# A decoder layer's cross attention: TensorE makes the next turned scores and scores before values and turning of y

### What is the reference?

```python
def _L0_xattn_ref(query, key, value, Wq, bq, Wk, bk, Wv, bv, Wo, bo):
    ...
    Q = proj(query, Wq, bq)
    K = proj(key, Wk, bk)
    V = proj(value, Wv, bv)
    scores = jnp.einsum('bhqd,bhkd->bhqk', Q, K) * sm_scale
    attn = jax.nn.softmax(scores, axis=-1)
    ctx = jnp.einsum('bhqk,bhkd->bhqd', attn, V)
    ctx = ctx.transpose(0, 2, 1, 3).reshape(B, S, D)
    out = jnp.einsum('bsd,ed->bse', ctx, Wo) + bo
    return out
...
x = x + _L0_xattn_ref(_layernorm(x, axis=-1), ctx_1024, ctx_1024, ...)
```

### What does the change do?

In `step` of cross attention's TensorE queue, the three calls for y's stages are moved behind the calls for the next turned scores and scores. The other engines' queues are not touched.

```diff
             if live:
-                if group_at(b, t, V_LAG) is not None:
-                    values_of_four(group_at(b, t, V_LAG))
-                if group_at(b, t, Z_LAG) is not None:
-                    turn_y(group_at(b, t, Z_LAG))
-                if chunk_at(b, t, BACK_LAG) is not None:
-                    turn_back(chunk_at(b, t, BACK_LAG))
                 if t % 2 and t < 15:
                     turned_scores(b, t + 1)
                     if t < 13 and not (first and t < 5):
...
                 if more and t == 15:
                     turned_scores(b + 1, 0)
                     scores_for_maxima(b + 1, 2)
+                if group_at(b, t, V_LAG) is not None:
+                    values_of_four(group_at(b, t, V_LAG))
+                if group_at(b, t, Z_LAG) is not None:
+                    turn_y(group_at(b, t, Z_LAG))
+                if chunk_at(b, t, BACK_LAG) is not None:
+                    turn_back(chunk_at(b, t, BACK_LAG))
```

### Where does the old version spend its time?

One profiled execution on the slowest core, in us unless ns is written; L12 is line 12 of the kernel. 1 busy time (PEld: TensorE's weight loads), 2 busy tenths in 40 slices (PEclk: granted clock), 3 DMA queues, 4 the chain that ended last, 5 costly groups with the idle time before them and its releaser, 6 DMA issues.

```text
span 223.4 us, 4284 instructions; the slowest of 8 cores (221.0 to 223.4 us)
## 1 busy us (share of the span) xinstructions
PE 203.4 (91%) x1484; PEld 155.0 (69%) x1484; DVE 151.8 (68%) x373; ACT 116.0 (52%) x303; POOL 95.8 (43%) x154
## 2 busy tenths in 40 slices
PE   8998999999999997999879999999859996699884
PEld 8876377848876785877767666787445763588773
DVE  2179967997897356687443486637667618798995
ACT  2102543965478667887543437954542342384670
POOL 0346658898788254547501225039222002115500
PEclk9999999999999999999999999999885559999999
DMA  4965861493033581100000065000000000000002
GB/s 124 235 206 167 173 157 35 100 245 95 15 94 83 102 219 36 51 0 3 0 0 3 0 178 204 0 1 4 0 1 3 0 0 0 0 3 0 0 3 94
DMA packets 13157, 14.73 MB, mean 66 GB/s; under 512 B 3024, under 2 KB 9680, under 8 KB 13136
## 3 DMA queue, kind: packets, MB, share of 16 engines
q1 hardware_dynamic: 12944, 14.20, 24.5%
q10 hardware_dynamic: 192, 0.26, 0.5%
HBM read 9.73 MB, written 0.52 MB: 46 GB/s over the span
## 4 chain that ended last, share of the span: by engine, by line
PE 71%; DVE 15%; DMA 5%; ACT 3%; issue 3%; SPq 0%; DVEq 0%; ACTq 0%
DMA x_prob_t<-c_w_q 5%; PE y L1409 4%; PE turned L732 4%; PE score L718 3%; PE y L748 3%; PE turned L806 3%; PE out_bank L683 3%; PE pair L683 3%; PE pair L1288 3%; PE out_bank L638 3%; DVE f_act_out L1884 2%; PE score L1987 2%; PE pair L1290 2%; PE pair L1289 2%; PE score L1391 2%
## 5 line engine op out<-in xcount | busy, mean ns | idle before, releaser
L383 POOL TENSOR_TENSOR s_rotated<-s_straight,s_crossed 128x512 f32<-128x512 f32 x16 | 20.9, 1305 | 15.2 <-DVE s_crossed L544 12.5
L397 POOL TENSOR_SCALAR s_prob<-s_prob,s_rden 128x128 f32<-128x128 f32 x32 | 18.0, 562 | 16.5 <-DVE s_rden L579 16.4
L573 DVE TENSOR_REDUCE s_nmax<-score 128x1 f32<-128x128 f32 (+1 forms) x42 | 12.8, 346 | 5.2 <-PE score L721 5.2
L1674 POOL TENSOR_SCALAR f_act_out<-f_h,f_taps,f_conv_bias 128x256 f32<-128x256 f32 x8 | 4.9, 614 | 26.6 <-DVE f_h L1843 26.6
L718 PE MATMUL score<-s_kq 64*128 64x128 f32 (+1 forms) x84 | 14.7, 349 | 1.4 <-ACT s_prob L461 1.4
L732 PE MATMUL turned<-ident,s_prob 128*128 128x128 f32 x96 | 15.2, 273 | 0.6 <-ACT s_prob_t L453 0.6
L471 ACT ACTIVATE s_yt_hi<-y,s_bias_v 128x256 fp32r<-128x256 f32 x16 | 7.6, 476 | 15.4 <-PE y L750 15.4
L399 POOL TENSOR_SCALAR s_prob<-s_prob,s_rden 128x256 f32<-128x256 f32 x32 | 15.3, 477 | 0.0
L453 ACT COPY s_prob_t<-turned 128x384 f32<-128x384 f32 x24 | 11.6, 484 | 4.8 <-PE turned L732 4.7
L590 DVE SCALAR_TENSOR_TENSOR s_yt_lo<-y,s_bias_v,s_yt_hi 128x256 fp32r<-128x256 f32 x16 | 7.6, 477 | 9.3 <-ACT s_yt_hi L471 9.2
L1210 DVE TENSOR_REDUCE x_nmax<-score 128x2 fp32r<-128x512 f32 x14 | 9.3, 686 | 6.5 <-PE score L1371 5.0
(11 more groups left out here) (262 smaller groups left out, 678.0 us busy)
## 6 DMA issues: line engine op xcount, KB each, us to landing
s_kq<-s_rotated SPq DMA_DIRECT2D x60, 64.0 KB, 2.4
s_wqk<-a_w_qk SPq DMA_DIRECT2D x8, 256.0 KB, 6.6
f_w_in<-f_w SPq DMA_DIRECT2D x2, 1024.0 KB, 8.4
s_wv<-a_w_v SPq DMA_DIRECT2D x2, 512.0 KB, 8.1
x<-x SPq DMA_DIRECT2D x2, 256.0 KB, 5.3
x<-a_w_o SPq DMA_DIRECT2D x1, 512.0 KB, 7.1
s_stage<-a_w_o SPq DMA_DIRECT2D x1, 512.0 KB, 7.9
x_prob_t<-c_w_k SPq DMA_DIRECT2D x1, 512.0 KB, 5.9
```

The costliest lines, as they stand in the source:

```text
L383: nc.gpsimd.tensor_tensor(rotated[:, g % 2, :, n % 2, :], straight[:, n % 2, :, :], crossed[:, n % 2, :, :], ALU.add).then_inc(rotated_don ...
L397: nc.gpsimd.tensor_scalar(pr[:, 0:P], pr[:, 0:P], rden[:, h % 4, 0:1], 1.0, ALU.mult, ALU.mult)
L573: last = nc.vector.tensor_reduce(nmax[:, t % 4, q:q + 1], s_bank(b, t)[:, keys], axis=AX.X, op=ALU.max, negate=True)
```

### How fast was the old version?

| what | value |
|---|---|
| time, median of 3 runs | 226.58 us (225.46 to 226.64) |
| profiled execution, its own time | 225.22 us |
| its span, slowest core | 223.4 us |
| PE busy | 203.4 us (91%), 1484 instructions |
| DVE busy | 151.8 us (68%) |
| ACT busy | 116.0 us (52%) |
| chain that ended last | PE 71%, DVE 15%, DMA 5% |
| PE clock in 128 to 143 / 150 to 160 / 160 to 167.4 / 167.4 to 185 us | 1.00 / 1.00 / 0.73 / 0.53 |

### What did the forecast say?

In cross attention the in-order queues of TensorE and VectorE hold each other. Step losses of 1.7, 1.7, 1.3, 1.1 and 1.1 sum to 6.9 us, less 0.7 is 6.2: 226.6 + 6.2 = 232.8 us, 8 in 10 between 229.4 and 236.8.

### What happened to the run time?

Change in run time: +5.2%.

The kernel became slower: 238.2 us (237.99 to 238.33, 4 runs) against 226.59 us, a ratio of 1.052 (95% interval 1.049 to 1.056), or 11.6 us more.

A forecast was written before the change was run, and what follows sets the result against it.

The forecast's parts named there:

- only turn_y stands in odd steps: Cross attention: of the moved work only turn_y changes place; values and turn_back, in even steps, keep theirs; no work added.
- the next maxima and the split would come late: VectorE's queue: reciprocal starts about 1.3 to 1.8 us later, delaying next heads' maxima and batch 0's step 11 split.
- Step 7 of batch 1: Cross attention: TensorE already waited 2.24 us for maxima here; later maxima were to lose about 1.7 us.
- Step 11 of batch 0: Cross attention, split of turned x before q projection: of 1.8 us delay about 0.5 is slack, 1.3 us lost.
- Step 3 of batch 1: Cross attention: TensorE already waited 1.01 us for maxima here; later maxima were to lose about 1.7 us.
- Step 7 of batch 0: Cross attention, statistics between reciprocal and maxima: a loss put at 1.1 us, after the gain.
- the copy wait: TensorE's wait for copied y, to be saved: 0.49 us in batch 1's step 11, as much in batch 0's step 7.
- Step 11 of batch 1: Cross attention, quantising between reciprocal and maxima: a loss put at 1.1 us, after the gain.
- the waits in the last steps: Last steps of batch 1: the waits for VectorE left there should take back about 0.7 us of the loss.
- a longer or shorter stretch at half clock: TensorE's clock around 160 to 185 us: held only by the range of 229.4 to 236.8 us.
- The strongest way to the other side: VectorE keeps slack; turned scores and exponentials come earlier, about 0.4 us in four steps: 225.0 us; chance of faster 0.05.

### Why was the prediction wrong?

The prediction was 232.8 us (229.4 to 236.8), with a chance of 0.88 for slower. The kernel is slower, by 11.6 us and not by 6.2.

The main cause of the measured outcome: VectorE works its queue in order, and the division of y stands in it ahead of the next heads' maxima and of the split of turned x. The change made TensorE turn y about 1.8 us later in each such step, so VectorE stood idle ahead of the division (3.61 us in step 11 of batch 0, 5.80 us in step 7 of batch 1), and TensorE then waited for what stood behind it. Its waits grew by 6.5 us, and behind them its granted clock fell to half, which made up most of the rest of the 11.6 us. With TensorE's new order kept and only VectorE's division put behind the maxima, the kernel took 228.34 us against 225.74 us before, ratio 1.010 (1.006 to 1.013), where the change alone has 1.052 (whether the kernel before would also gain from that was not run). The Trainium skill, "Perfetto Trace Analysis", section "Tensor Engine Instruction (MATMUL, LD_WEIGHTS)", says that VectorE and ScalarE are strictly first in, first out. By that rule the trace agrees: the other half of the split was ready at 140.79 us, VectorE had nothing to do, and it began the split at 142.77, behind the division.

Point by point:

- That of the moved work only turn_y stands in odd steps, and nothing is added: right. The instruction order shows just that. Step 15 of batch 0, which the sum left out, got no new wait.
- That the next maxima and the split would come late, and where: right. TensorE's waits in cross attention grew from 8.8 to 15.3 us. Step 7 of batch 1 was put at 1.7 us and measured 4.00 - 2.24 = 1.76. Step 11 of batch 0 was put at 1.3 and measured 1.23. Step 3 of batch 1 was put at 1.7 and measured 1.36 + 0.70 - 1.01 = 1.05, because the delayed turn_back took a part of the same delay. Step 7 of batch 0 was put at 1.1 after the gain and measured 1.43 + 0.47 - 0.49 = 1.4: once the copy wait was gone, the turned scores there waited 0.47 us for maxima instead, so the gain forecast there was nothing. Step 11 of batch 1 was put at 1.1 and measured 0.70 + 0.55 + 0.23 - 0.49 = 1.0. The forecast sum was 6.9 us, the measured one 6.4.
- That the waits in the last steps would take 0.7 us back: wrong, though small. They are as long as before (1.08, 1.32 and 1.08 us). The net forecast of 6.2 us comes near the measured waits only because this and the 0.5 us too much in the sum cancel.
- The step that failed is the clock of TensorE. The sum had zero for it, and the range only a longer or shorter stretch at half clock between 160 and 185 us. It is worth 5 to 6 us. In batch 0, TensorE had full clock and no gap between 134 and 149 us. With the change it waited 1.43 us and 1.23 us there, and the clock fell to half behind each wait, to a mean of 0.77 in this stretch. In batch 1 the stretch from 162 to 196 us has a mean of 0.60, where the kernel before has 0.65 from 157 to 186 us. The mean clock of a core fell from 0.95 to 0.92 (medians), which is 2 x 0.05 x 223 = 22 us at half clock before and 2 x 0.082 x 234 = 38 us after. From 120 us on, in the part with the changed order, PE's busy time grew by 6.2 us for the same matmuls.

The clock was tested by itself. With the changed order and matmuls without use put into those waits, VectorE's results came as late as before behind each turn_y (3.3, 2.9 and 4.4 us to the next turned scores, where it was 3.3, 2.9 and 4.7), but the clock stayed at 1.00 in batch 0's stretch and at 0.84 in batch 1's, and the kernel took 228.91 us in place of 238.2 (ratio to the kernel before 1.012 against 1.052). That is about 9 us for about 28 us less at half clock (38 to 2 x 0.023 x 226 = 10), 0.3 us for each. At this price the 16 us that the change added cost about 5 us (an estimate), and with 6.5 us of waits that makes 11.5 of the measured 11.6. The price is known less well than that sounds: among the cores of one and the same kernel, whose clocks differ a little, the span grows by 0.3 to 0.45 us for each us at half clock (straight-line fits, kernel by kernel), which would make it 5 to 7 us. The profiled cores agree from another side: from 120 us on, 6.2 us more busy time and 6.4 us more idle time.

The Trainium skill, "TensorE: Matmul & The Clock Gate", section "Terms", puts the penalty at the throttled time times (1 - K/N), a half at 4/8. By that page the 16 us would cost 8 us, an estimate. On the two profiled cores, from 120 us on, the time at half clock also grew by about 16 us (103.4 us at a mean of 0.90 before, 116 us at 0.84 after), and PE's busy time by 6.2 us: less than the page's 8, as TensorE was idle in a part of the slow stretches (7.5 of the 34 us from 162 to 196). That the price in the kernel's time is only about 0.3 for each us may be because a part of the slow work would otherwise have been waiting for VectorE; this was not shown by itself.

The strongest way to the other side (turned scores start earlier, 225.0 us) didn't come. The exponentials may start earlier, but they were not what TensorE waited for.

With turn_y moved in batch 0 alone a core's median span was 5.5 us longer, in batch 1 alone 5.1 us, and with both 10.65. So each part of the change loses, and the two add up within about 1 us. One thing stays open: with batch 0 alone moved, the untouched batch 1 had 23.8 us at half clock against 20.3. Why a shift in time should do that was not tried.

### What carries over to other kernels?

Before work on one engine is moved later, look at who is released by it, and at what stands behind that instruction in the other engine's queue: the loss here fell on results that had nothing to do with the moved work. Moving the consumer in the other queue along with it took back four fifths of the loss. And when a change adds waits to an engine that was busy throughout at full clock, price the matmuls behind the wait at half clock too, since here that cost nearly as much as the waits themselves.

### What did the runs show of the hardware that was not expected?

Waits of 1.43 and 1.23 us on TensorE, a few us apart and in a stretch that was otherwise busy, were each followed by a fall of the granted clock from 1.00 (2.4 GHz) to 0.50 (1.2 GHz). Before the change there were no such gaps in this stretch, and no fall. Nine matmuls on an identity in these two waits, about 0.22 us each and with no use for the result, kept the clock at 1.00 there; with 21 more in the waits of the second batch the kernel was about 4% faster. Whether such filling would also help the kernel before, which has 20 to 22 us at half clock itself, was not tried.
